# A sorted mixture-of-experts stage behind a graph network: where the first block list, the empty-row fills and the row buffers are placed

## The diff under test

The first list's prefix sums and rows are computed one step sooner on VectorE (in the step of group 14 in place of that of group 15), and its turn on TensorE and its copy move ahead within the step of group 15. Rows and results have 24 buffers. The 28 fills are split: 14 are issued by SyncE, two behind each of the first seven loads of the second list, and 14 by ScalarE, two behind the gelus of each of the blocks 14 to 20, each pair with a register load of its own of two region ends.

```diff
@@ -69,10 +69,13 @@
     WAKING = 12
     X_BUFS = 4
     ROW_BUFS = 3
-    BLOCK_BUFS = 16
+    BLOCK_BUFS = 24
     UP_BUFS = 8
     ROUND = 1.5 * 2.0 ** 30
     LIST_BEHIND = 12
+    FILLS = ((0, PAIRS // 2), (PAIRS // 2, PAIRS))
+    FILLS_AT_ONCE = 2
+    FILL_BEHIND = 14
     FAR = 2.0 * NOWHERE * P
 
     ctx = ExitStack()
@@ -314,6 +317,13 @@
                 skip_runtime_bounds_check_because="the smaller of NOWHERE and a sum that is not below zero")
             return values
 
+        def load_ends(engine, low, high):
+
+            _, values = nc.values_load_multi_w_load_instructions(
+                ends_int[0:1, low:high], engines=[engine], min_val=0, max_val=(NOWHERE - 1) * P,
+                skip_runtime_bounds_check_because="a region's first row and at most TOKENS behind it")
+            return values
+
         def pair_of(slot):
 
             return (slot * 993) >> 16
@@ -343,16 +353,10 @@
                              pair_up[bass.ds(pair_of(slot), 1)].rearrange("o p h -> (o p) h")
                              ).then_inc(block_up_loaded[u], DONE)
 
-            def fill_ends():
-
-                sp.wait_ge(ends_known, 1)
-                for low in range(0, PAIRS, AT_ONCE):
-                    high = min(low + AT_ONCE, PAIRS)
-                    _, region_ends = nc.values_load_multi_w_load_instructions(
-                        ends_int[0:1, low:high], engines=[mybir.EngineType.SP], min_val=0, max_val=(NOWHERE - 1) * P,
-                        skip_runtime_bounds_check_because="a region's first row and at most TOKENS behind it")
-                    for end in region_ends:
-                        sp.dma_start(sorted_rows[bass.ds(end, P), :], empty_rows[:]).then_inc(ends_filled, DONE)
+            def fill_ends(low):
+
+                for end in load_ends(mybir.EngineType.SP, low, low + FILLS_AT_ONCE):
+                    sp.dma_start(sorted_rows[bass.ds(end, P), :], empty_rows[:]).then_inc(ends_filled, DONE)
 
             load_x(0)
             sp.dma_start(adj_sb[:], adj_t).then_inc(graph_loaded, DONE)
@@ -384,7 +388,6 @@
                         sp.wait_ge(rows_placed[group % ROW_BUFS], rows_landed(group))
                     sp.wait_ge(list_ready, 1)
                 if j == EARLY:
-                    fill_ends()
                     for group in range(GROUPS - ROW_BUFS, GROUPS):
                         sp.wait_ge(rows_placed[group % ROW_BUFS], rows_landed(group))
                     sp.wait_ge(list_ready, 2)
@@ -393,6 +396,9 @@
                 if chunk_of(j) is not None:
                     slots_at, chunk_at = load_slots(mybir.EngineType.SP, j), j
                 load_block(j, slots_at[j - chunk_at])
+                if 0 <= j - EARLY < (FILLS[1][1] - FILLS[1][0]) // FILLS_AT_ONCE:
+                    sp.wait_ge(ends_known, 1)
+                    fill_ends(FILLS[1][0] + (j - EARLY) * FILLS_AT_ONCE)
             for r in range(BLOCK_BUFS):
                 last = max(j for j in range(BLOCKS) if j % BLOCK_BUFS == r)
                 sp.wait_ge(block_stored[r], block_landed(last))
@@ -735,16 +741,12 @@
             split(a_t, a_hi, a_lo, a_split_hi, a_split)
             dve.wait_ge(consts_ready, 1)
             for s in range(GROUPS):
-                if s == GROUPS - 1:
-                    list_sums(0, 2, 4)
                 if 1 <= s:
                     add_graph(s - 1)
                 if s == GROUPS - 1:
-                    list_sums(0, 4, 5)
+                    list_out(0)
                 if 2 <= s:
                     choose(s - 2)
-                if s == GROUPS - 1:
-                    list_rows(0)
                 if 1 <= s:
                     second_norm(s - 1)
                 if s == 0:
@@ -766,15 +768,14 @@
                 if 2 <= s:
                     weigh(s - 2)
                     find_places(s - 2)
-                if s == GROUPS - 1:
-                    list_out(0)
                 s3_low(s)
                 if s == GROUPS - 2:
                     list_ends(0)
                 if s + 1 < GROUPS:
                     ah_low(s + 1)
                 if s == GROUPS - 2:
-                    list_sums(0, 0, 2)
+                    list_sums(0, 0, 5)
+                    list_rows(0)
             add_graph(GROUPS - 1)
             block_weigh(0)
             choose(GROUPS - 2)
@@ -893,6 +894,11 @@
                 block_hidden(j)
                 if j == 5:
                     turned(GROUPS - 1)
+                if 0 <= j - FILL_BEHIND < (FILLS[0][1] - FILLS[0][0]) // FILLS_AT_ONCE:
+                    act.wait_ge(ends_known, 1)
+                    low = FILLS[0][0] + (j - FILL_BEHIND) * FILLS_AT_ONCE
+                    for end in load_ends(mybir.EngineType.Activation, low, low + FILLS_AT_ONCE):
+                        act.dma_start(sorted_rows[bass.ds(end, P), :], empty_rows[:]).then_inc(ends_filled, DONE)
 
         @block.tensor
         def _(pe):
@@ -1048,12 +1054,12 @@
 
             for s in range(GROUPS):
                 graph_hidden2(s, 0)
+                if s == GROUPS - 1:
+                    turn_list(0)
                 graph_hidden2(s, 1)
                 graph_out(s, 0)
                 graph_hidden2(s, 2)
                 graph_out(s, 1)
-                if s == GROUPS - 1:
-                    turn_list(0)
                 graph_hidden2(s, 3)
                 if s + 1 < GROUPS:
                     graph_ax(s + 1)
```

## What the kernel has to compute

```python
def _slconv(x, adj, S, W):                       # S is adj here
    return jnp.einsum('nm,bmh->bnh', adj * S, jnp.einsum('bnf,fh->bnh', x, W))
h = relu(_slconv(layernorm(x), adj, adj, W1))    # x: 64 x 128 x 128
h = relu(_slconv(h, adj, adj, W2))               # 128 -> 256 -> 512 -> 128 features
x = x + _slconv(h, adj, adj, W3)
t = layernorm(x).reshape(8192, 128)              # tokens
probs = softmax(t @ router_w.T)                  # 8 experts
rw, re = top_k(probs, 2);  rw = rw / rw.sum(-1)
out = t
for e in range(8):
    y = gelu(t @ w1[e] + b1[e]) @ w2[e] + b2[e]
    out = out + combine[:, e:e + 1] * y          # combine: rw at the two chosen experts, else 0
x = x + out
```

## Baseline

| what | before |
|---|---|
| time, median of 3 runs | 436.85 us |
| profiled execution: time, span | 436.93 us, 435.2 us |
| mean granted clock of TensorE, as a share | 0.944 |
| PE, PEld (matmul, weight load) busy | 377.0 us (87%), 345.7 us (79%) |
| DVE, ACT, POOL busy | 239.3 us (55%), 215.4 us (50%), 245.3 us (56%) |
| DMA | 50.57 MB, mean 116 GB/s |

### Profiler output for the unedited kernel

One profiled execution on the slowest core, in us unless ns is written; L12 is line 12 of the kernel. 1 busy time (PEld: TensorE's weight loads), 2 busy tenths in 40 slices (PEclk: granted clock), 3 DMA queues, 4 the chain that ended last, 5 costly groups with the idle time before them and its releaser, 6 DMA issues.

```text
span 435.2 us, 9333 instructions
## 1 busy us (share of the span) xinstructions
PE 377.0 (87%) x2738; PEld 345.7 (79%) x2738; DVE 239.3 (55%) x1096; ACT 215.4 (50%) x518; POOL 245.3 (56%) x341
## 2 busy tenths in 40 slices
PE   4699999999999999999999997877803989998970
PEld 4588998998998998999899896766803989988860
DVE  2605367657756757756755674587500555555550
ACT  3245454454464554545445441545601767776650
POOL 5352147457546555654755545367770677777771
PEclk9889999999999999999999999699965999999995
DMA  6046002102201201211210111965777799888830
GB/s 202 4 141 227 2 25 74 59 16 75 75 13 62 74 27 50 74 39 38 74 50 0 51 50 46 269 183 172 206 254 225 213 278 271 255 235 231 231 77 0
DMA packets 44159, 50.57 MB, mean 116 GB/s; under 512 B 7002, under 2 KB 38684, under 8 KB 44107
## 3 DMA queue, kind: packets, MB, share of 16 engines
q1 hardware_dynamic: 38094, 37.24, 30.2%
q0 software_dynamic: 6016, 12.74, 8.2%
HBM read 33.32 MB, written 18.45 MB: 119 GB/s over the span
## 4 chain that ended last, share of the span: by engine, by line
PE 64%; SPq 15%; issue 7%; DMA 3%; DVE 3%; POOL 3%; ACT 1%; POOLq 0%; DVEq 0%
PE chain_ps L948 13%; PE pair_ps L900 8%; PE pair_ps L901 7%; PE pair_ps L902 7%; PE pair_ps L928 7%; SPq L342 5%; SPq L337 5%; PE ax_ps L909 3%; DMA block_rows<-sorted_rows 3%; SPq L355 3%; PE route_ps L969 3%; PE h_ps L918 2%; PE h_ps L998 2%; PE pair_ps L1011 2%; PE h_ps L919 2%
## 5 line engine op out<-in xcount | busy, mean ns | idle before, releaser
L492 POOL DMA_INDIRECT out_dram<-block_out,block_rows x92 | 89.7, 975 | 40.3 <-DVE block_out L721 21.9
L483 POOL DMA_INDIRECT sorted_rows<-rows,dest x64 | 62.7, 979 | 69.5 <-DVE dest L639 54.9
L837 ACT ACTIVATE h_t<-pair_ps 128x512 f32<-128x512 f32 x64 | 38.3, 598 | 88.5 <-PE pair_ps L902 88.5
L948 PE MATMUL chain_ps<-w_sb,h_t 128*128 128x128 f32 x512 | 67.8, 276 | 0.0
L948 PEld LDWEIGHTS chain_ps<-w_sb,h_t 128*128 128x128 f32 x512 | 65.2, 192 | 3.1
L716 DVE SCALAR_TENSOR_TENSOR block_sum<-pair_ps,block_rows 128x128 f32<-128x128 f32 x92 | 32.2, 350 | 62.5 <-PE pair_ps L1011 61.2
L861 ACT ACTIVATE block_hid<-h_ps,block_up 128x128 f32<-128x128 f32 x184 | 57.6, 365 | 18.1 <-PE h_ps L998 17.0
L900 PE MATMUL pair_ps<-ah_hi,w_hi 128*128 128x512 f32 x128 | 56.0, 438 | 4.0 <-DVE a_lo L545 3.3
L1011 PE MATMUL pair_ps<-down_sb,block_hid 128*128 x368 | 59.1, 284 | 0.0
L998 PE MATMUL h_ps<-block_xt,block_up 128*128 128x128 f32 x368 | 58.9, 285 | 0.0
L901 PE MATMUL pair_ps<-ah_lo,w_hi 128*128 128x512 f32 x128 | 51.7, 404 | 0.0
(11 more groups left out here) (136 smaller groups left out, 728.6 us busy)
## 6 DMA issues: line engine op xcount, KB each, us to landing
block_rows<-sorted_rows SPq DMA_DIRECT2D x92, 130.0 KB, 3.0
block_up<-in_pair_up SPq DMA_DIRECT2D x92, 129.0 KB
x_sb<-in_x SPq DMA_DIRECT2D x16, 256.0 KB, 3.0
sorted_rows<-empty_rows SPq DMA_DIRECT2D x29, 130.0 KB, 2.2
down_sb<-in_pair_down SPq DMA_DIRECT2D x1, 3584.0 KB, 12.5
out_dram<-block_out,block_rows POOLq DMA_INDIRECT x92, 2.9
sorted_rows<-rows,dest POOLq DMA_INDIRECT x64, 3.0
w_raw<-in_gnn_w SPq DMA_DIRECT2D x1, 512.0 KB, 4.5
```

The source lines that it names most:

```text
L483: nc.gpsimd.indirect_dma_start(out=sorted_rows, out_offset=bass.IndirectOffsetOnAxis(ap=dest[group % 2][:, b:b + 1], axis=0), in_=rows[r][ ...
L492: nc.gpsimd.indirect_dma_start(out=out, out_offset=bass.IndirectOffsetOnAxis(ap=block_rows[r][:, ID_AT:ID_AT + 1].bitcast(u32), axis=0), i ...
L837: nc.scalar.activation(h2_t[:, j, :], pair_ps[j % 2][:], ACT.Relu).then_inc(h2_ready, 1)
L948: last = nc.tensor.matmul(chain_ps[:, b * F:(b + 1) * F], h2_t[:, j, b * P:(b + 1) * P], w3_sb[:, j, :], start=(j == 0 and b == 0), stop=( ...
```

## A guess before measuring

TensorE waits for rows and is not the limit where the change acts; GpSimd's stores set a floor of some 420 us. 436.85 - 5 - 17.7 + 9.5 = 423.7, so 424 us, between 417 and 432.

## Timing with the edit

New time over old: 0.9717, so faster.

With the change the kernel takes 423.9 us (median of 4 runs, 423.07 to 425.44) against 436.31 us before (4 runs): ratio 0.9717, 95% interval 0.9678 to 0.9756, or 12.4 us.

A forecast was written before the change was run, and what follows sets the result against it.

The forecast's parts named there:

- the hole between the lists: TensorE's longest wait for rows, 17.7 us between the first and second list; claimed to go entirely.
- the late first list: Waits for rows mostly at the first blocks, 5.4 us together; the sooner list was to take away about 5 us.
- the late stores: SyncE's loads waiting for stores, as block 24 for block 8's; with 24 buffers block 25 comes some 20 us sooner.
- ScalarE's fills stall seven blocks: 14 fills and seven register loads on ScalarE, about 11.5 us; 2 us hide, some 9.5 stall blocks 14 to 20.
- the lead: Time SyncE gains by reaching block 25 some 20 us sooner; its own 14 fills were to fit into it.
- Its sum for buffers and fills together: Two terms of the forecast time: 17.7 us off for TensorE's wait between the lists, 9.5 us added for ScalarE's stall.
- a floor for the last store: GpSimd issues a store every 1.28 us, 86 remain from about 299; last near 409, kernel some 420 us.
- The way to slower: ScalarE's register loads and issues take 23 us, TensorE at half clock adds about 4; about 440 us, slower 0.06.

## Looking back

### Why the prediction was right, and where its reasons were not

The main cause of the measured 12.4 us is that SyncE's queue gets through the first list and the 28 fills sooner. In all eight kernels that were run, from the one before to the whole change, the last block is done 77.6 to 79.1 us after SyncE issues the load of block 34, whatever TensorE, ScalarE or the hole between the lists did ahead of it; the change brings that load from 343.26 to 329.64, 13.6 us (the two profiled executions differ by 13.7, the medians by 12.4). SyncE's timelines, before and after:

```profile
343.26 0.33 SPq L337 DMA_DIRECT2D block_rows<-sorted_rows  x1
```

```profile
329.64 0.33 SPq L347 DMA_DIRECT2D block_rows<-sorted_rows  x1
```

Its three parts contribute about alike: taking back the sooner list alone costs 4.5 us (429.08 us), taking back the buffers alone 3.3 (428.1), taking back the split fills alone 3.2 (427.79); on the kernel before, buffers alone gain 4.3 (432.85) and split fills alone 5.1 (432.2). These are differences of the ratios to the time before, times 436.6 us; by their intervals each is uncertain by 1 to 3 us, and the interval with the buffers taken back overlaps that of the change.

A constant distance to the end does not yet name the queue as what sets it: block 34's end on VectorE keeps one as well (70.0 to 71.5 us). Three readings do. First, this queue goes at its own pace behind block 25: of the 11.6 us for which it waited for ScalarE's gelus in the kernel after, 10.3 stand before 300 us. SyncE's waits, from 260 and from 300 to 421 us:

```profile
SPq L352 <- ACT block_hid L862: 11.6, 10, 2.8
```

```profile
SPq L352 <- ACT block_hid L862: 1.3, 2, 0.9
```

From 330 to 402 us SyncE has no recorded wait for another engine or a store in any of the eight kernels. Second, each block from 34 on is done 6.8 to 9.4 us after SyncE issued its load, in all eight, so TensorE and the engines behind it do not fall back. Third, TensorE is able to go faster than these loads come: with rows at hand it turned blocks 24 to 27 every 1.11 us, while the loads from block 34 on come every 1.24 us. TensorE's timeline in the kernel after, the turns of blocks 26 and 27 and, behind ScalarE's stall, the waits for the rows of 31 and 32:

```profile
318.97 0.27 PE L995 MATMUL ax_ps<-ident,block_rows 128*128 128x128 f32 x1
320.08 0.27 PE L995 MATMUL ax_ps<-ident,block_rows 128*128 128x128 f32 x1
...
326.97 0.33 PE L995 MATMUL ax_ps<-ident,block_rows 128*128 128x128 f32 x1 [1.45 <-DMA block_rows<-sorted_rows]
329.51 0.33 PE L995 MATMUL ax_ps<-ident,block_rows 128*128 128x128 f32 x1 [1.20 <-DMA block_rows<-sorted_rows]
```

Point by point:

- The prediction held that the late first list costs about 5 us at the first blocks, and that this is carried to the end. Right: the first block is done 5.2 us sooner, and with the list late again the kernel took 429.08 us, 4.5 more.
- It held that the hole of TensorE between the lists, 17.7 us long, goes. Right as a fact: the longest wait for rows fell to 1.5 us, and block 24, behind the hole before, gained 20.7 us on block 21. Two blocks whose rows had come, 23 and 24, sat in it too: TensorE's program turns block 25 ahead of the last products of block 23, in order.
- It held that 24 buffers carry SyncE past the late stores, so that it reaches block 25 some 20 us sooner. The size was near (26.6 us), but most of it is the fills' new place: with 24 buffers alone on the kernel before, block 25 went out 4.0 us sooner and TensorE's hole stayed 15.3 us long; with the split fills alone it went out 17.3 us sooner.
- It held that ScalarE's fills stall seven blocks by 9.5 us. Nearly the size: blocks 15 to 21 took 17.3 us, and 8.1 where all fills were on SyncE, so 9.2. But the prediction added it to the end as a cost, and that step fails: with all 28 fills on SyncE and no such stall the kernel took 426.17 us, not less than the change's 423.9. In the change TensorE waits for the rows of blocks 30 to 32 from 324 us on, some 9 us behind the stall; without the stall it would only have come to that wait earlier.
- It held that SyncE's own 14 fills fit into the lead. This failed: the seven steps of blocks 25 to 31 took 22.1 us (304.77 to 326.88), TensorE waited for the rows of blocks 30 to 32, and from block 24 to block 30 the change lost 4.4 us against the kernel before.
- Its sum for buffers and fills together, -17.7 + 9.5 = -8.2, was met by 7.9 us (the change with the late list, 0.9819 of the time before), and that it came out so closely is luck: against the kernel before, the blocks of the kernel after lose 8.1 us from 14 to 21, gain 20.7 to 24 and lose 4.4 to 30, 8.2 together. Counted so, the hole gave 3.0 us more and the stall took 1.4 less than forecast, and the 4.4 behind them, put at nothing, offset both. The sum was right; reading it as "a hole of 17.7 us is worth 17.7" was not. With all fills put back between the lists a hole of 14.8 us came back, and the kernel took 427.79 us, 3.2 more. What stands in this hole is SyncE's 28 fills, which the change only moves to other places.
- It set a floor for the last store at about 409 us, by GpSimd's pace of one store per 1.28 us. It was not reached. GpSimd's backlog of stores was used up at block 29, stored at 329.88 after it was done at 328.74; the last store went out at 412.03.
- The way to slower, fills that cost ScalarE 23 us and leave TensorE at half clock for some blocks, did not come: ScalarE's stall was 9.2 us for 14 fills and seven register loads, 1.3 us for each pair, and the granted clock was 1.00, 0.78 and 0.88 in the three windows of 5 us from 305 to 320 us.

Moving half of the fills to ScalarE gains little, and the windows show what goes with it. SyncE alone, with fills and no loads, the kernel before (columns: us, PE, PEld, DVE, ACT, POOL busy, granted clock, DMA share, GB/s):

```profile
320.00:325.00 5.00, 0.00 (x0) 0.00 (x0) 0.00 (x0) 0.00 (x0) 3.77 (x5) 0.50 0.81 259
325.00:330.00 5.00, 0.00 (x0) 0.00 (x0) 0.00 (x0) 0.00 (x0) 1.37 (x2) 0.50 0.81 263
```

the kernel with all 28 fills on SyncE, loads among them:

```profile
320.00:325.00 5.00, 2.77 (x12) 2.12 (x11) 1.05 (x3) 0.90 (x3) 3.78 (x5) 0.50 0.91 258
325.00:330.00 5.00, 3.15 (x14) 2.79 (x15) 1.05 (x3) 1.14 (x4) 2.51 (x4) 0.50 0.96 293
```

and the kernel after, while both engines issue fills, loads among them:

```profile
305.00:310.00 5.00, 3.09 (x25) 2.71 (x24) 2.11 (x6) 1.35 (x7) 3.89 (x4) 1.00 1.00 318
310.00:315.00 5.00, 3.47 (x20) 2.94 (x20) 1.05 (x3) 1.45 (x7) 3.81 (x4) 0.78 1.00 318
```

The DMA engines went from a share of 0.81 to 1.00, and from about 260 to 318 GB/s; but with loads among the fills SyncE alone already reached 0.91 and 0.96, and up to 293 GB/s, so only the rest goes with the second issuer. In the kernel after, SyncE's steps of one load and two fills took 3.0, 3.0, 4.0 and 3.3 us from 304.77 on and 2.7, 3.4 and 2.7 behind that; whether the full DMA engines lengthened the first ones was not tried. The Trainium skill, "DMA: Bandwidth & Descriptors", section "Issuing engines are not separate DMA queues", says that transfers from different issuers run on the same 16 DMA engines and interleave, so that a second issuer saves only the time of issuing. This case agrees as far as its noise allows: with the second issuer SyncE's seven steps of loads and fills take 22.1 us in place of 26.6, and the kernel gains 1.4 us, by the ratios to the time before of 0.9717 with the change and 0.9748 with all fills on SyncE, whose intervals overlap.

Open: what holds SyncE's queue to 1.24 us for each of the last 57 blocks (loads at 329.64 to 400.39 in the kernel after). Of the 57 steps 42 took 1.07 to 1.11 us; the longer ones, up to 2.46 us, hold the register loads of the list and some issues that took longer than the usual 0.33 us. In that stretch the DMA share is 0.87. Whether the issue itself or the busy DMA engines set this pace was not tried; TensorE's records fill 97% of the time there, but at its 1.11 us for each block it would have been done sooner.

### What to carry to other kernels

Where a queue feeds the busiest engine and sets the pace behind a hole, the hole is worth no more than the time that this queue saves: follow one later point of the queue (here the load of block 34, behind all the fills) through both kernels, and its shift is the gain. First make sure that the queue waits for nobody behind that point. Work that is spread between loads does not vanish from the queue; here it cost again where the lead ran out, and a stall on another engine was free, since the rows came later still. When three parts of a change act on one queue, take back each alone: here each was worth between a quarter and somewhat over a third of the gain (3.2 to 4.5 of 12.4 us), though the trace put nearly all of it into one hole.

### What the runs showed of the hardware

Issuing 130 KB fills took about as long on ScalarE as on SyncE. ScalarE's timeline in the kernel after, its first pair of fills and the second:

```profile
297.99 0.62 ACT L862 ACTIVATE block_hid<-h_ps,block_up 128x128 f32<-128x128 f32 x2 [0.23 <-issue]
298.84 1.54 ACTq L901 DMA_DIRECT2D sorted_rows<-empty_rows  x2
300.49 0.28 ACT L854 ACTIVATE block_xt<-ax_ps 128x128 f32<-128x128 f32 x1 [1.88 <-issue]
300.66 0.62 ACT L862 ACTIVATE block_hid<-h_ps,block_up 128x128 f32<-128x128 f32 x2
301.28 0.83 ACTq L901 DMA_DIRECT2D sorted_rows<-empty_rows  x2
```

The first pair took 1.54 us, the second 0.83 and the other five 0.84 to 0.91, against 0.89 to 1.04 for SyncE's seven pairs. ScalarE has no other record meanwhile, so even the shorter pair holds its program longer than the two gelus of a block (0.62 us).

TensorE's granted clock fell to 0.50, the lower level of 1.2 GHz, in the windows of the kernel before in which it had nothing to do (320 to 330 us); in the kernel after, with TensorE still 3.09 of 5 us busy from 305 to 310, it stayed at 1.00 there and was 0.78 in the next window. With all 28 fills on SyncE TensorE was busy 1.61 of 5 us from 310 to 315, still at a clock of 1.00; in the next three windows the clock was 0.62, 0.50 and 0.50, with TensorE busy for 3.55, 2.77 and 3.15 of 5 us.
